# An audio tower on one core: router logits taken from the raw residual stream instead of the normalised one

## The chip, the cores and the metric

The kernel runs on one core of a Trainium2 chip. The time is the device time of one launch in microseconds (us). The engines are TensorE (PE, with its weight loads as PEld), VectorE (DVE), ScalarE (ACT), GpSimd (POOL) and SyncE (SP, here a DMA queue). Each engine takes its own instructions in the order written; they wait for one another on semaphores. A PSUM bank (`ps[:, b, :]`) holds 128 x 512 float32.

## The reference, cut to what matters

```python
proj = einsum('bpf,fd->bpd', patches, W) + b            # 64 x 10 patches of 256, D = 128
h = (proj - mean) * rsqrt(var + 1e-3) * gamma + beta
h = h + attention(layernorm(h))                         # 8 heads, 10 keys, distance bias, out_proj
x2 = layernorm(h)                                       # (h - m) / sqrt(v + 1e-5)
router_logits = x2 @ router_w.T                         # 16 experts
top_vals, top_idx = top_k(router_logits, 2)
weights = softmax(top_vals)
out = h + sum over the two experts of weight * ((silu(x2 @ wg) * (x2 @ wu)) @ wd)
```

There are 640 tokens, so 5 tiles of 128 tokens; two neighbouring patches of all 64 sequences make one tile. Everything is float32.

## The kernel before, in words

**Embedding and keys.** The input `xw`, the constants with all small weights (`cst`, from `table_dram`, on ACT's queue, line 412) and the expert weights (`expW`, SP's queue) are loaded. PE projects the patches (lines 846 to 851), DVE and POOL normalise (lines 562 to 599; the powers are on POOL, line 369), PE transposes the normalised tiles (`xn`, line 859) behind a train of empty matmuls (`keep_clock`, line 837) and makes keys, queries and values (lines 869 to 875). POOL adds the output bias to the stream (`hb`, line 376).

**Attention, per tile i.** DVE multiplies queries with keys (`multiply`, line 632; POOL does tile 4, line 381). PE sums over the head dimension (`scores`, line 877), ACT copies (`take_scores`), PE transposes (`scores_T`, line 899). DVE subtracts the maximum (`minus_max`), ACT takes the exponent (`exponent`, line 435), DVE divides (`softmax`) and multiplies with the values (`weigh`, line 654). PE sums over keys by ten transposes (`sum_keys`, line 905), ACT copies the heads (`take_heads`, line 439), and PE multiplies them with the output projection on top of the residual (`project`, line 915); `stream_ps(t)` is the raw stream, in PSUM.

**Routing, per tile.** DVE takes mean and variance (`stream_stats`, line 660). ACT makes the inverse deviation by Ln and Exp and writes the normalised row into `pay` (`normalised`, line 444, five instructions). PE transposes that row (`normal_T`), ACT copies it (`take_normal`), PE multiplies with the router weights (`logits`, line 927). DVE finds the two largest logits and one-hot rows and copies the row for the second expert (`route`, line 666). ACT makes the exponent and its sum with 1 (`odds`). PE counts ranks (`ranks`, line 931) from a running sum `cum` that DVE keeps. DVE makes the two weights, then the two row numbers in the dispatch buffer (`slots`, line 679). POOL scatters the two copies of the tile to `disp` (line 387, ten indirect DMAs in all).

**Experts.** PE counts the tokens of each expert (line 983), runs `keep_clock(16, FREED)`, which is 32 empty matmul instructions (line 986), and waits for the copies of the stream `h2` (line 498) and the weights. SP waits until all ten scatters have landed (line 327) and loads the first four blocks of rows (`xs`, line 329). Then 17 blocks are transposed (`rows_T`, line 993), multiplied (line 997 on) and scattered (line 392) or combined, and the sum is written.

**What sets the order.** The order on each engine is written out by hand: lists of these helpers for PE (lines 941 to 986), ACT (lines 471 to 499) and DVE (lines 697 to 730). An engine that waits in one helper holds up all helpers behind it. A float32 matmul is two PE instructions (a pair), a transpose one.

Of the kernel before, what the change touches and what calls it, by code (L numbers as in the profile page):

```python
# [14 lines left out]
P = 128  # L15
B = 64
# [40 lines left out]
C_BQKV = C_WROUTE + E  # L57
# [25 lines left out]
def audio_tower(nc, first, rows_d, gb, t_head, table, toks, expert_w, out):  # L83
    with ExitStack() as ctx:
# [32 lines left out]
        qT = sb("qT", [P, P])  # L117
# [14 lines left out]
        x2T = sb("x2T", [P, T, P])  # L132
# [3 lines left out]
        cum = sb("cum", [P, T, TOPK, E])  # L136
        chosen = sb("chosen", [1, E])
        ed = sb("ed", [P, T])
# [75 lines left out]
        x2T_ps = sem("x2T_ps")  # L214
        x2T_ready = sem("x2T_ready")
        lg_ps = sem("lg_ps")
        top_ready = sem("top_ready")
        ed_made = sem("ed_made")
        ed_ready = sem("ed_ready")
        oh_ready = sem("oh_ready")  # L220
        cum_ready = sem("cum_ready")
# [37 lines left out]
        FREED = 7  # L259
# [12 lines left out]

        def filled(t):

            return (cst[:, C_EBASE:C_EBASE + TOPK * E].rearrange("p (j e) -> p j e", j=TOPK) if t == 0
                    else cum[:, t - 1, :, :])
# [20 lines left out]
        def stream_ps(t):  # L297

            return ps[:, SCORES[t], 3 * P:3 * P + D]
# [59 lines left out]
        def _(pool):  # L359
# [48 lines left out]
        def _(act):  # L408
# [16 lines left out]
            nc.scalar.copy(qT[:, :], ps[:, QUERIES + 1, 0:P]).then_inc(q_ready, 1)  # L425
# [17 lines left out]

            def normalised(t):
# [4 lines left out]
                act.wait_ge(al, 3 * t + 1)  # L449
                nc.scalar.activation(rstd[:, t:t + 1], lnv[:, t:t + 1], ACT.Exp, scale=-0.5).then_inc(al, 1)  # L450
                act.wait_ge(al, 3 * t + 2)
                nc.scalar.activation(nmr[:, t:t + 1], negm[:, t:t + 1], ACT.Copy,
                                     scale=rstd[:, t:t + 1]).then_inc(al, 1)
                act.wait_ge(al, 3 * t + 3)
# [3 lines left out]
            def take_normal(t):  # L458
                act.wait_ge(x2T_ps, t + 1)
                nc.scalar.copy(x2T[:, t, :], ps[:, ROUTE, 0:P]).then_inc(x2T_ready, 1)  # L460

            def odds(t):

                act.wait_ge(top_ready, t + 1)
                nc.scalar.activation(ed[:, t:t + 1], top[:, t, 0:1], ACT.Exp, bias=top[:, t, 1:2],
                                     scale=-1.0).then_inc(ed_made, 1)
                act.wait_ge(ed_made, t + 1)
                nc.scalar.activation(ed1[:, t:t + 1], ed[:, t:t + 1], ACT.Identity,
                                     bias=ones[:, 0:1]).then_inc(ed_ready, 1)
# [17 lines left out]
            odds(1)  # L487
            normalised(2)
            take_heads(4)
            take_normal(2)  # L490
            odds(2)
            for t in range(3, T):
                normalised(t)
                take_normal(t)
                odds(t)
            for t in range(T):
                act.wait_ge(slot_ready, t + 1)
                nc.scalar.copy(h2[:, t, :], stream_ps(t)).then_inc(h2_ready, 1)
# [44 lines left out]
        def _(dve):  # L543
# [122 lines left out]
            def route(i):  # L666
# [9 lines left out]
                dve.wait_ge(x2_ready, i + 1)  # L676
                nc.vector.tensor_copy(pay[:, 1, i, 0:D], pay[:, 0, i, 0:D])

            def slots(t):

                dve.wait_ge(oh_ready, t + 1)
                if t >= 1:
                    dve.wait_ge(cum_ready, t)
# [5 lines left out]
                rank = ps[:, SCORES[t], 2 * P:2 * P + TOPK * E].rearrange("p (j e) -> p j e", j=TOPK)  # L689
# [7 lines left out]
            for i in range(3):  # L697
                multiply(i, 0, S // 2)
                multiply(i, S // 2, S)
            minus_max(0)  # L700
            multiply(3, 0, S // 2)
            softmax(0)
            multiply(3, S // 2, S)
# [17 lines left out]
            stream_stats(2)  # L721
            route(1)
            slots(1)
# [387 lines left out]
```

## Time and profile before

| what | value |
|---|---|
| runs | 106.55, 106.61, 107.25 us; median 106.61 |
| the profiled execution | 107.21 us, of which the span of the profile is 105.4 us |
| PE, PEld busy | 88.4 us (84%), 72.7 us (69%) |
| DVE, ACT, POOL busy | 68.0 us (65%), 33.3 us (32%), 31.7 us (30%) |
| mean granted clock of TensorE | 0.937 |

The span runs from the first to the last instruction; the remaining 1.8 us lie outside it. Times in rows are us from the span's start. A row of a timeline gives start, duration, engine, line, operation, output and inputs with their shapes, count, and in brackets the idle time before it with the one who ended it. A pair's end is modelled, since matmuls are pipelined. The granted clock is 1.00 at 2.4 GHz and 0.50 at 1.2 GHz.

### The profile page before, as it was taken

To read this page: it belongs to the slowest core of one execution; us is meant where nothing else is said; L and a number is where in the kernel's file an instruction comes from. 1 tells how busy PE (TensorE), PEld (TensorE's weight loads), DVE (VectorE), ACT (ScalarE), POOL (GpSimd) and SP (SyncE) were. 2 spreads that over 40 slices of the span, in tenths; PEclk is the share of its full clock that TensorE was granted. 3 is DMA by queue.
4 is the path that set the end of the run, shared out by engine and by line. 5 is a ranking of instruction groups with operands and counts; after the bars stand their busy time and mean duration, and the time that the engine had idled before them with its cause. 6 is when DMAs were issued, how large, how long until landed. Compare 5 with 4: busy or idle time off the path is not lost.

```text
span 105.4 us, 1939 instructions
## 1 busy us (share of the span) xinstructions
PE 88.4 (84%) x570; PEld 72.7 (69%) x571; DVE 68.0 (65%) x237; ACT 33.3 (32%) x125; POOL 31.7 (30%) x35
## 2 busy tenths in 40 slices
PE   5999984999999969488535999999999999999700
PEld 5998962788889859277333999466766767599600
DVE  2049999595988886884653560066777878785630
ACT  0500021440111252836764610444344343331000
POOL 5004372190000000074457330003556575630000
PEclk9999999999999999999985557999999999999995
DMA  2854999999999998000110113222323111006005
GB/s 42 263 214 201 402 404 388 408 305 354 420 415 443 426 384 258 7 25 29 51 51 26 32 51 82 62 63 51 76 55 81 55 39 35 20 30 234 21 0 124
DMA packets 7645, 17.45 MB, mean 166 GB/s; under 512 B 916, under 2 KB 5147, under 8 KB 7126
## 3 DMA queue, kind: packets, MB, share of 16 engines
q1 hardware_dynamic: 6276, 15.09, 39.8%
q0 software_dynamic: 736, 1.23, 3.7%
q10 hardware_dynamic: 626, 1.04, 3.1%
q8 instruction: 4, 0.07, 0.3%
q14 instruction: 3, 0.02, 0.1%
HBM read 9.78 MB, written 7.87 MB: 168 GB/s over the span
## 4 chain that ended last, share of the span: by engine, by line
PE 53%; DVE 10%; ACT 9%; issue 9%; POOL 8%; DMA 6%; POOLq 1%; DVEq 1%
PE ps L895 11%; PE ps L838 9%; PE ps L997 7%; POOL ybuf L392 6%; PE ps L911 5%; DMA yb<-ybuf 4%; PE ps L1010 2%; PE ps L863 2%; DMA ybuf<-ys,yi 2%; PE ps L871 2%; PE ps L929 2%; ACT pay L455 2%; PE ps L888 2%; PE ps L850 2%; POOL rstd L369 2%
## 5 line engine op out<-in xcount | busy, mean ns | idle before, releaser
L392 POOL DMA_INDIRECT ybuf<-ys,yi x13 | 12.8, 983 | 18.7 <-DVE ys L775 11.7
L387 POOL DMA_INDIRECT disp<-pay,slot x10 | 9.8, 980 | 28.4 <-DVE slot L694 26.8
L997 PE MATMUL ps<-expW,xsT 128*128 (+1 forms) x34 | 17.5, 600 | 0.4 <-issue 0.2
L838 PE MATMUL ps<-zeros 128*128 128x128 f32 x86 | 14.6, 347 | 1.3 <-DVE zeros L556 1.3
L838 PEld LDWEIGHTS ps<-zeros 128*128 128x128 f32 x86 | 14.1, 259 | 1.0 <-DVE zeros L556 1.0
L763 DVE TENSOR_TENSOR hid<-sg,ps 128x256 f32<-128x256 f32 x17 | 7.2, 421 | 9.6 <-ACT sg L510 8.9
L895 PE MATMUL ps<-prod,cst 128*80 128x128 f32 x100 | 13.0, 276 | 0.0
L895 PEld LDWEIGHTS ps<-prod,cst 128*80 128x80 f32 x100 | 11.1, 150 | 0.8 <-issue 0.8
L1010 PE MATMUL ps<-expW,hidT 128*128 (+1 forms) x68 | 10.4, 275 | 0.0
L504 ACT COPY xsT<-ps 128x128 f32<-128x128 f32 x17 | 4.5, 266 | 18.4 <-PE ps L993 18.4
L1003 PEld LDWEIGHTS ps<-cst,hid 128*128 128x128 f32 x34 | 4.7, 142 | 8.1 <-issue 6.8
L1010 PEld LDWEIGHTS ps<-expW,hidT 128*128 128x128 f32 x68 | 8.9, 192 | 0.0
L768 DVE COPY hidT<-ps 128x256 f32<-128x256 f32 x17 | 7.2, 424 | 1.2 <-PE ps L1003 1.2
L283 DVE TENSOR_TENSOR prodv<-v,ps 128x1280 f32<-128x1280 f32 x5 | 7.4, 1478 | 0.1
L267 DVE TENSOR_TENSOR prod<-ps,kT 128x640 f32<-128x640 f32 x8 | 6.1, 817 | 1.1 <-PE ps L872 1.1
L510 ACT ACTIVATE sg<-ps 128x256 f32<-128x256 f32 x17 | 6.6, 387 | 0.4 <-PE ps L997 0.2
L1003 PE MATMUL ps<-cst,hid 128*128 128x128 f32 x34 | 6.5, 274 | 0.1
L911 PE MATMUL ps<-cst,prodv 128*128 128x128 f32 x50 | 6.3, 274 | 0.0
L369 POOL TENSOR_TENSOR rstd<-mve,cst 128x3 f32<-128x3 f32 (+1 forms) x4 | 3.2, 800 | 9.8 <-DVE mve L574 7.3
L997 PEld LDWEIGHTS ps<-expW,xsT 128*128 128x128 f32 x34 | 5.1, 190 | 1.3 <-issue 0.9
L911 PEld LDWEIGHTS ps<-cst,prodv 128*128 128x128 f32 x50 | 5.7, 145 | 0.0
L420 ACT COPY xnT<-ps 128x256 f32<-128x256 f32 x3 | 1.1, 373 | 12.5 <-PE ps L859 12.5
(132 smaller groups left out, 147.7 us busy)
## 6 DMA issues: line engine op xcount, KB each, us to landing
expW<-expert_w_dram SPq DMA_DIRECT2D x4, 1536.0 KB, 24.9
disp<-blank SPq DMA_DIRECT2D x1, 5240.0 KB, 17.3
xs<-disp SPq DMA_DIRECT2D x17, 65.5 KB, 1.8
cst<-table_dram ACTq DMA_DIRECT2D x1, 663.0 KB, 5.8
ybuf<-zeros SPq DMA_DIRECT2D x1, 640.0 KB, 28.9
xw<-first_dram SPq DMA_DIRECT2D x1, 480.0 KB, 3.5
yb<-ybuf SPq DMA_DIRECT2D x1, 384.0 KB, 3.7
iota<-toks_dram SPq DMA_DIRECT2D x1, 320.0 KB, 28.5
```

Of the source, the lines that this page charges most:

```text
L283: return engine.tensor_tensor(prodv[:, i % 3, :].rearrange("p (n d) -> p n d", d=DH), v[:, :].rearrange("p (n d) -> p n d", d=DH), weights ...
L387: nc.gpsimd.indirect_dma_start(out=disp, out_offset=bass.IndirectOffsetOnAxis(ap=slot[:, t, j:j + 1], axis=0), in_=pay[:, j, t, :], in_off ...
L392: nc.gpsimd.indirect_dma_start(out=ybuf, out_offset=bass.IndirectOffsetOnAxis(ap=yi[:, u:u + 1], axis=0), in_=ys[:, u, :], in_offset=None, ...
L510: nc.scalar.activation(sg[:, b, :], ps[:, GATE[b], 0:F], ACT.Silu).then_inc(sg_ready, 1)
L763: nc.vector.tensor_tensor(hid[:, b % 2, :], sg[:, b, :], ps[:, GATE[b], F:2 * F], ALU.mult).then_inc(hid_ready, 1)
L768: nc.vector.tensor_copy(hidT[:, b, :, :].rearrange("p c s -> p (c s)"), ps[:, HID_T, 0:F]).then_inc(hidT_ready, 1)
L838: mm(ps[:, bank, 0:P], zeros[:, :], zeros[:, :], start=True, stop=True)
L895: last = mm(o, cst[:, w:w + S * H], prod[:, i, k * P:(k + 1) * P], start=False, stop=(k == S - 1))
L911: last = mm(ps[:, HEADS[i % 2], 0:P], prodv[:, i % 3, k * P:(k + 1) * P], ident, is_transpose=True, start=(k == 0), stop=(k == S - 1))
L997: mm(ps[:, GATE[b], :], xsT[:, b, :], expW[:, bass.ds(w * WROW, 2 * F)], start=True, stop=True).then_inc(g_ps, 1)
L1003: last = nc.tensor.transpose(ps[:, HID_T, c * P:(c + 1) * P], hid[:, b, c * P:(c + 1) * P], ident)
L1010: last = mm(ps[:, RESULT[b], 0:D], hidT[:, b, c, :], expW[:, bass.ds(w * WROW + (2 * F + c * D), D)], start=(c == 0), stop=(c == 1))
```

## The change

The logits no longer wait for the normalised row. Router weights `wrc` are centred once over D (so that the mean of a row drops out), and `wor` is the output projection times `wrc`. The logits of a tile are then the transposed residual times `wrc` plus the heads times `wor`. They lack the factor 1/deviation, which does not change which two are largest; the gap between the two enters the weights' exponent with that factor as its scale. The weights come from Exp and Ln on ACT: with e the exponent of the gap, the first is exp(-ln(1 + e)), the second e times that. The table gets 128 more columns. `normal_T`, `take_normal`, `odds` and the running sum `cum` go; ranks are summed by PE over the one-hot tiles so far, in one place of PSUM that each tile must leave before the next. The residual is transposed during attention (`residual_T`). POOL takes over the products of tile 3 and the copy for the second expert. The copy `h2` moves into `normalised`, the raw stream moves into the banks of the heads, so that `sum_keys(i)` waits for `h2` of tile i-2. The order on PE, ACT and DVE is written anew.

```diff
+        C_WBACK = C_WROUTE + E
+        C_BQKV = C_WBACK + D
...
-        FREED = 7
+        FREED = 6
+        ON_DVE = 3
...
         def stream_ps(t):
-            return ps[:, SCORES[t], 3 * P:3 * P + D]
+            return ps[:, HEADS[t % 2], P:P + D]
+        def ranks_ps():
+            return ps[:, ROUTE, 0:TOPK * E]
...
# POOL
-            products(nc.gpsimd, T - 1, qT[:, :]).then_inc(prod_ready, 1)
+            for i in range(ON_DVE, T):
+                products(nc.gpsimd, i, qT[:, (i - ON_DVE) * P:(i - ON_DVE + 1) * P]).then_inc(prod_ready, 1)
             pool.wait_ge(s_filled, 16)
             for t in range(T):
+                pool.wait_ge(x2_ready, t + 1)
+                nc.gpsimd.tensor_copy(pay[:, 1, t, 0:D], pay[:, 0, t, 0:D]).then_inc(twin_ready, 1)
+                pool.wait_ge(w_ready, t + 1)
                 pool.wait_ge(slot_ready, t + 1)
                 for j in range(TOPK):
+                    if j == 1:
+                        pool.wait_ge(twin_ready, t + 1)
                     nc.gpsimd.indirect_dma_start(
...
# ACT
+            nc.scalar.activation(rs[:, :], routeW, ACT.Copy, scale=-1.0 / D).then_inc(rs_ready, 1)
+            act.wait_ge(wrc_ps, 1)
+            nc.scalar.copy(wrc[:, :], ps[:, IDLE, 2 * P:2 * P + E]).then_inc(wrc_ready, 1)
+            act.wait_ge(wor_ps, 1)
+            nc.scalar.copy(wor[:, :], ps[:, IDLE, 3 * P:3 * P + E]).then_inc(wor_ready, 1)
...
+            def take_residual():
+                act.wait_ge(hbT_ps, 1)
+                nc.scalar.copy(hbT[:, 0:4, :].rearrange("p t b -> p (t b)"), ps[:, HEADS[0], :])
+                nc.scalar.copy(hbT[:, 4, :], ps[:, HEADS[1], 2 * P:3 * P]).then_inc(hbT_ready, 1)
             def normalised(t):
                 act.wait_ge(stats_ready, t + 1)
...
                 nc.scalar.activation(nmr[:, t:t + 1], negm[:, t:t + 1], ACT.Copy,
                                      scale=rstd[:, t:t + 1]).then_inc(al, 1)
+                nc.scalar.activation(ed[:, t:t + 1], gap[:, t:t + 1], ACT.Exp,
+                                     scale=rstd[:, t:t + 1]).then_inc(al, 1)
+                act.wait_ge(al, 6 * t + 3)
                 nc.scalar.activation(pay[:, 0, t, 0:D], stream_ps(t), ACT.Identity,
                                      bias=nmr[:, t:t + 1], scale=rstd[:, t:t + 1]).then_inc(x2_ready, 1)
+                act.wait_ge(al, 6 * t + 4)
+                nc.scalar.activation(ed1[:, t:t + 1], ed[:, t:t + 1], ACT.Ln, bias=ones[:, 0:1]).then_inc(al, 1)
+                nc.scalar.copy(h2[:, t, :], stream_ps(t)).then_inc(h2_ready, 1)
+                act.wait_ge(al, 6 * t + 5)
+                nc.scalar.activation(pay[:, 0, t, D + 1:D + 2], ed1[:, t:t + 1], ACT.Exp, scale=-1.0).then_inc(al, 1)
+                act.wait_ge(al, 6 * t + 6)
+                nc.scalar.activation(pay[:, 1, t, D + 1:D + 2], ed[:, t:t + 1], ACT.Copy,
+                                     scale=pay[:, 0, t, D + 1:D + 2]).then_inc(w_ready, 1)
-            for i in range(3):
-                take_scores(i)
-                exponent(i)
+            take_scores(0)
+            exponent(0)
+            take_scores(1)
+            take_residual()
+            exponent(1)
+            take_scores(2)
+            exponent(2)
             take_heads(0)
             take_scores(3)
+            normalised(0)
             take_heads(1)
             exponent(3)
-            normalised(0)
-            take_normal(0)
             take_scores(4)
+            normalised(1)
             take_heads(2)
-            odds(0)
             exponent(4)
-            normalised(1)
-            take_normal(1)
+            normalised(2)
             take_heads(3)
...
+            normalised(3)
             take_heads(4)
...
+            normalised(4)
...
# DVE, route and slots
-                dve.wait_ge(x2_ready, i + 1)
-                nc.vector.tensor_copy(pay[:, 1, i, 0:D], pay[:, 0, i, 0:D])
+                nc.vector.tensor_tensor(gap[:, i:i + 1], top[:, i, 1:2], top[:, i, 0:1], ALU.subtract)
...
-                nc.vector.tensor_tensor(cum[:, t, :, :], filled(t), oh[:, t, :, :], ALU.add).then_inc(cum_ready, 1)
-                dve.wait_ge(ed_ready, t + 1)
-                need(mark(nc.vector.reciprocal(pay[:, 0, t, D + 1:D + 2], ed1[:, t:t + 1])))
-                nc.vector.tensor_tensor(pay[:, 1, t, D + 1:D + 2], ed[:, t:t + 1], pay[:, 0, t, D + 1:D + 2], ALU.mult)
...
             softmax(2)
+            weigh(2)
+            route(0)
             stream_stats(0)
-            weigh(2)
             minus_max(3)
-            stream_stats(1)
             softmax(3)
             weigh(3)
-            route(0)
+            route(1)
+            stream_stats(1)
+            slots(0)
             minus_max(4)
-            slots(0)
             softmax(4)
             weigh(4)
+            route(2)
             stream_stats(2)
-            route(1)
             slots(1)
+            route(3)
             stream_stats(3)
-            route(2)
+            slots(2)
+            slots(3)
+            route(4)
             stream_stats(4)
-            slots(2)
...
+            slots(4)
...
# PE
-            keep_clock(19)
+            keep_clock(15)
             pe.wait_ge(in_table, 16)
+            mm(ps[:, IDLE, 2 * P:2 * P + E], ident, routeW, start=True, stop=False)
+            pe.wait_ge(rs_ready, 1)
+            mm(ps[:, IDLE, 2 * P:2 * P + E], ones[:, :], rs[:, :], start=False, stop=True).then_inc(wrc_ps, 1)
+            pe.wait_ge(wrc_ready, 1)
+            mm(ps[:, IDLE, 3 * P:3 * P + E], cst[:, C_WBACK:C_WBACK + D], wrc[:, :],
+               start=True, stop=True).then_inc(wor_ps, 1)
+            pe.wait_ge(wor_ready, 1)
+            keep_clock(4)
...
             def sum_keys(i):
                 pe.wait_ge(wv_ready, i + 1)
-                if i >= 2:
-                    pe.wait_ge(oT_ready, i - 1)
+                if i < 2:
+                    pe.wait_ge(hbT_ready, 1)
+                else:
+                    pe.wait_ge(h2_ready, i - 1)
...
+            def logits(i):
+                mm(logits_ps(i), hbT[:, i, :], wrc[:, :], start=True, stop=False)
+                pe.wait_ge(oT_ready, i + 1)
+                mm(logits_ps(i), oT[:, i, :], wor[:, :], start=False, stop=True).then_inc(lg_ps, 1)
             def project(i):
-                if i == 0:
-                    pe.wait_ge(hb_ready, 1)
                 mm(stream_ps(i), ident, hb[:, i, :], start=True, stop=False)
-                pe.wait_ge(oT_ready, i + 1)
                 mm(stream_ps(i), oT[:, i, :], outW, start=False, stop=True).then_inc(a_ps, 1)
...
             def ranks(i):
+                if i >= 1:
+                    pe.wait_ge(slot_ready, i)
+                mm(ranks_ps(), cst[:, C_ONE:C_ONE + P], cst[:, C_EBASE:C_EBASE + TOPK * E], start=True, stop=False)
+                for t in range(i):
+                    mm(ranks_ps(), cst[:, C_ONE:C_ONE + P], oh[:, t, :, :].rearrange("p j e -> p (j e)"),
+                       start=False, stop=False)
                 pe.wait_ge(oh_ready, i + 1)
...
             scores(1, 2, S)
+            residual_T()
             scores(2, 0, 2)
...
             scores(3, 6, S)
+            logits(0)
             project(0)
-            sum_keys(1)
             scores(4, 0, 2)
             scores_T(3)
+            sum_keys(1)
+            scores(4, 2, 6)
+            logits(1)
             project(1)
-            scores(4, 2, 5)
-            normal_T(0)
-            scores(4, 5, 8)
-            logits(0)
-            scores(4, 8, S)
+            ranks(0)
+            scores(4, 6, S)
             sum_keys(2)
             scores_T(4)
-            ranks(0)
+            logits(2)
             project(2)
-            normal_T(1)
-            logits(1)
+            ranks(1)
             sum_keys(3)
+            logits(3)
             project(3)
-            ranks(1)
+            ranks(2)
             sum_keys(4)
-            normal_T(2)
-            logits(2)
+            ranks(3)
+            logits(4)
             project(4)
-            ranks(2)
...
+            ranks(4)
+            pe.wait_ge(slot_ready, T)
+            for t in range(T):
+                last = mm(ps[:, ROUTE, P:P + TOPK * E], cst[:, C_ONE:C_ONE + P],
+                          oh[:, t, :, :].rearrange("p j e -> p (j e)"), start=(t == 0), stop=(t == T - 1))
             last.then_inc(cnt_ps, 1)
             keep_clock(16, FREED)
```

## Rows read from the trace of the kernel before

**Rows 1.** The chain that ended last, in order of time: start, us, what.
```profile
34.79 0.22 PE ps L921 x2
35.02 1.09 PE ps L911 x10
...
58.26 0.43 PE ps L938 x2
...
59.51 6.23 PE ps L838 x32
65.73 0.23 PE ps L993
```

**Rows 2.** Timeline of SP's queue, 60 to 66.5 us.
```profile
63.23 1.87 SPq L329 DMA_DIRECT2D xs<-disp  x4
```

**Rows 3.** DMA issues: form, KB each, median us from issue to landing.
```profile
xs<-disp SPq DMA_DIRECT2D x17, 65.5 KB, 1.8
cst<-table_dram ACTq DMA_DIRECT2D x1, 663.0 KB, 5.8
```

**Rows 4.** Timeline of POOL: a power, the products of tile 4, the last scatters.
```profile
8.96 0.88 POOL L369 TENSOR_TENSOR rstd<-mve,cst 128x3 f32<-128x3 f32 x1 [6.89 <-DVE mve L574]
...
20.62 2.92 POOL L267 TENSOR_TENSOR prod<-qT,kT 128x1280 f32<-128x1280 f32 x1 [4.06 <-ACT qT L425]
...
59.47 0.96 POOL L387 DMA_INDIRECT disp<-pay,slot  x1 [1.80 <-DVE slot L694]
60.73 0.96 POOL L387 DMA_INDIRECT disp<-pay,slot  x1 [0.30 <-issue]
```

**Rows 5.** Stretches: length, busy PE, PEld, DVE, ACT, POOL, granted clock, DMA share, GB/s.
```profile
51.00:52.00 1.00, 0.40 (x4) 0.29 (x3) 0.90 (x7) 0.93 (x5) 0.00 (x0) 1.00 0.21 67
...
53.00:54.00 1.00, 0.23 (x2) 0.13 (x2) 0.66 (x5) 0.48 (x2) 0.70 (x2) 1.00 0.20 67
54.00:55.00 1.00, 0.64 (x4) 0.52 (x4) 0.73 (x6) 0.93 (x6) 0.51 (x1) 0.76 0.01 0
...
64.00:65.00 1.00, 1.00 (x7) 1.00 (x7) 0.00 (x0) 0.00 (x0) 0.00 (x0) 0.62 0.42 103
```

**Rows 6.** Timeline of ACT, 42 to 52 us.
```profile
42.58 0.29 ACT L468 ACTIVATE ed<-ed,ones 128x1 f32<-128x1 f32 x1
42.78 0.22 ACT L437 ACTIVATE ps<-ps 128x80 f32<-128x80 f32 x1
...
46.57 0.37 ACT L441 ACTIVATE oT<-ps,cst 128x128 f32<-128x128 f32 x1 [1.62 <-PE ps L911]
46.84 0.28 ACT L465 ACTIVATE ed<-top 128x1 f32<-128x1 f32 x1
...
50.76 0.28 ACT L447 ACTIVATE lnv<-mv,eps 128x1 f32<-128x1 f32 x1
...
51.07 0.20 ACT L450 ACTIVATE rstd<-lnv 128x1 f32<-128x1 f32 x1
51.31 0.29 ACT L452 ACTIVATE nmr<-negm,rstd 128x1 f32<-128x1 f32 x1
51.64 0.46 ACT L455 ACTIVATE pay<-ps,nmr,rstd 128x128 f32<-128x128 f32 x1
```

**Rows 7.** Timeline of DVE, 43 to 47 us.
```profile
43.57 0.23 DVE L649 TENSOR_REDUCE den<-ps 128x8 f32<-128x80 f32 x1
...
44.35 1.49 DVE L283 TENSOR_TENSOR prodv<-v,ps 128x1280 f32<-128x1280 f32 x1
45.76 0.29 DVE L663 BATCH_NORM_STATS2 stats<-ps 128x6 f32<-128x128 f32 x1
...
46.19 0.15 DVE L670 MAX8 top<-ps 128x8 f32<-128x16 f32 x1
...
46.77 0.28 DVE L677 COPY pay<-pay 128x128 f32<-128x128 f32 x1
```

**Rows 8.** Timeline of PE, the last two transposes of the normalised input.
```profile
16.70 0.58 PE L859 MATMUL ps<-cst,xn 128*128 128x128 f32 x2 [1.30 <-DVE xn L598]
```

More of the change, by code:

```diff
@@ L135, in audio_tower @@
         oh = sb("oh", [P, T, TOPK, E])
-        cum = sb("cum", [P, T, TOPK, E])
+        count0 = sb("count0", [1, E])
         chosen = sb("chosen", [1, E])
+        gap = sb("gap", [P, T])
         ed = sb("ed", [P, T])
@@ L424, in _ @@
             act.wait_ge(qk_ps, 2)
-            nc.scalar.copy(qT[:, :], ps[:, QUERIES + 1, 0:P]).then_inc(q_ready, 1)
+            nc.scalar.copy(qT[:, :], ps[:, QUERIES + 1, 0:2 * P]).then_inc(q_ready, 1)
             act.wait_ge(v_ps, 1)
@@ L455, in normalised @@
+                act.wait_ge(al, 6 * t + 3)
                 nc.scalar.activation(pay[:, 0, t, 0:D], stream_ps(t), ACT.Identity,
                                      bias=nmr[:, t:t + 1], scale=rstd[:, t:t + 1]).then_inc(x2_ready, 1)
[L458 to L469, printed above, removed]
@@ L695, in slots @@
                                             AX_X, ALU.add).then_inc(slot_ready, 1)
-            for i in range(3):
+            for i in range(ON_DVE):
                 multiply(i, 0, S // 2)
@@ L709, in _ @@
             softmax(2)
+            weigh(2)
+            route(0)
             stream_stats(0)
-            weigh(2)
             minus_max(3)
-            stream_stats(1)
             softmax(3)
             weigh(3)
-            route(0)
+            route(1)
+            stream_stats(1)
+            slots(0)
             minus_max(4)
-            slots(0)
             softmax(4)
             weigh(4)
+            route(2)
             stream_stats(2)
-            route(1)
             slots(1)
+            route(3)
             stream_stats(3)
-            route(2)
+            slots(2)
+            slots(3)
+            route(4)
             stream_stats(4)
-            slots(2)
-            for t in range(3, T):
-                route(t)
-                slots(t)
+            slots(4)
             dve.wait_ge(cnt_ps, 1)
-            cnt = ps[0:1, ROUTE, P + 2 * E:P + 3 * E]
-            need(mark(nc.vector.tensor_tensor(chosen[:, :], cnt, cst[0:1, C_EBASE:C_EBASE + E], ALU.subtract)))
+            cnt = ps[0:1, ROUTE, P:P + TOPK * E]
+            need(mark(nc.vector.tensor_copy(count0[:, :], cnt[:, 0:E])))
+            need(mark(nc.vector.tensor_tensor(chosen[:, :], count0[:, :], cnt[:, E:TOPK * E], ALU.add)))
             need(mark(nc.vector.tensor_tensor(ovm[:, :, :], chosen[:, :].unsqueeze(2).broadcast_to([1, E, MAXB - 1]),
@@ L868, in _ @@
             pe.wait_ge(xnT_odd, 2)
-            for part, bank in ((1, KEYS), (0, QUERIES)):
+            for part, bank, n in ((1, KEYS, 8), (0, QUERIES, 2 * ON_DVE)):
                 w = cst[:, C_WQKV + part * D:C_WQKV + (part + 1) * D]
-                mm(ps[:, bank, :], w, xnT[:, 0:8, 0, :], start=(part == 1), stop=True)
-                mm(ps[:, bank + 1, 0:TOK - 512], w, xnT[:, 8:S, 0, :], start=(part == 1), stop=True).then_inc(qk_ps, 1)
+                mm(ps[:, bank, 0:n * B], w, xnT[:, 0:n, 0, :], start=(part == 1), stop=True)
+                mm(ps[:, bank + 1, 0:TOK - n * B], w, xnT[:, n:S, 0, :], start=(part == 1), stop=True).then_inc(qk_ps, 1)
             for k in range(S):
@@ L903, in scores_T, with residual_T @@
                                     cst[0:S * H, C_ID:C_ID + S * H]).then_inc(scores_ps, 1)
+            def residual_T():
+                pe.wait_ge(q_ready, 1)
+                pe.wait_ge(hb_ready, 1)
+                for t in range(4):
+                    nc.tensor.transpose(ps[:, HEADS[0], t * P:(t + 1) * P], hb[:, t, :], ident)
+                nc.tensor.transpose(ps[:, HEADS[1], 2 * P:3 * P], hb[:, 4, :], ident).then_inc(hbT_ps, 1)
             def sum_keys(i):
                 pe.wait_ge(wv_ready, i + 1)
-                if i >= 2:
-                    pe.wait_ge(oT_ready, i - 1)
+                if i < 2:
+                    pe.wait_ge(hbT_ready, 1)
+                else:
+                    pe.wait_ge(h2_ready, i - 1)
                 for k in range(S):
@@ L952, in _ @@
             scores(3, 6, S)
+            logits(0)
             project(0)
-            sum_keys(1)
             scores(4, 0, 2)
             scores_T(3)
+            sum_keys(1)
+            scores(4, 2, 6)
+            logits(1)
             project(1)
-            scores(4, 2, 5)
-            normal_T(0)
-            scores(4, 5, 8)
-            logits(0)
-            scores(4, 8, S)
+            ranks(0)
+            scores(4, 6, S)
             sum_keys(2)
             scores_T(4)
-            ranks(0)
+            logits(2)
             project(2)
-            normal_T(1)
-            logits(1)
+            ranks(1)
             sum_keys(3)
+            logits(3)
             project(3)
-            ranks(1)
+            ranks(2)
             sum_keys(4)
-            normal_T(2)
-            logits(2)
+            ranks(3)
+            logits(4)
             project(4)
-            ranks(2)
-            for t in range(3, T):
-                normal_T(t)
-                logits(t)
-                ranks(t)
-            pe.wait_ge(cum_ready, T)
-            for j in range(TOPK):
-                last = mm(ps[:, ROUTE, P + 2 * E:P + 3 * E], cst[:, C_ONE:C_ONE + P], filled(T)[:, j, :],
-                          start=(j == 0), stop=(j == TOPK - 1))
+            ranks(4)
[3 more added lines that the diff above has]
+                          oh[:, t, :, :].rearrange("p j e -> p (j e)"), start=(t == 0), stop=(t == T - 1))
             last.then_inc(cnt_ps, 1)
```

72 lines of the change are left out of this document (25 added, 47 removed).

## The prediction

> **What bounds the kernel now.** I read the chain that ended last first, then the stretches with the granted clock, then the order on each engine. In the chain PE is the bound up to the sum of keys of tile 1 (35.02). After that short steps of ACT, DVE and PE alternate, and from 59.51 to 65.73 the chain is the train of empty matmuls, 6.23 us, with the first transpose of the experts' rows right behind it [rows 1]. The other way to that point is nearly as long: the last scatter starts at 60.73 [rows 4], SP takes the landing of all ten and issues the row loads at 63.23, 2.5 us later [rows 2], and a load lands 1.8 us after its issue [rows 3], at about 65.0 to 65.5. So two things decide when the experts begin: the second scatter of tile 4, and the end of the train. Behind that point nothing is changed, so the time is the old one plus what this point moves. The train is slow because the clock is: 1.00 up to 54.5, 0.50 until about 64.75 [rows 5]. It fell behind a stretch in which PE was busy 0.40 and 0.23 of a microsecond; it rose only well inside the train.
>
> **The change part by part.**
>
> *Start.* Three pairs with small tables (0.22 each [rows 1]) and two round trips to ACT (some 0.4 each: a landing and a short copy) come in front of the transposes, about 1.5 us; the empty matmuls stay 19, four of them moved behind. Of that, 1.30 is idle time that DVE's last tiles end at 16.70 [rows 8]. I take nothing; it can cost 0.2, without that cover 1.5. The table grows from 663 to 728 KB, by 5.8 us per 663 KB [rows 3] 0.6 us later. The first power on POOL needs it, but is released by DVE at 8.96 [rows 4], so it was there before: I take nothing, at most 0.6. SP's fills and expert weights wait for the table too and start 0.6 later, long before their use.
>
> *Products of tile 3 to POOL.* Two products at 2.92 us [rows 4] from 20.7 end at 26.6; the scores of tile 3 come in the last few us before 35. DVE loses work where PE is the bound. Nothing.
>
> *More PE work in attention.* Five transposes at 0.109 (1.09 for ten) and two pairs for logits(0) at 0.22 [rows 1] put project(0), which ended at 35.01, at 36.0. The logits land near 35.6; DVE's route takes 0.58 (46.19 to 46.77) plus the gap at about 0.09, statistics 0.43, or 0.52 to their result [rows 7]. Statistics of tile 0 are ready at 36.75.
>
> *The new block on ACT.* normalised now holds ACT for all the weights. From its start: rstd at 0.31, nmr at 0.55 [rows 6]; the exponent of the gap at 0.75, as a one-element step with a pointer holds ACT 0.20 (42.58 to 42.78); the row at 0.95; its hold is not shown, so between 0.27 (the heads' copy, 46.57 to 46.84) and its own 0.46. I take 0.36. Then Ln at 1.31, h2 at 1.49, second Exp at 1.65, last product at 1.88: result at 2.17, ACT free at 2.08. With the bounds 1.99 to 2.18 free. The Trainium skill (ScalarE: Activation LUTs, What ACT_TABLE_LOAD costs) prices an activation at 186 ns plus 0.833 per element plus 93 per pointer, with an overlap of 93; by that the row's hold is an estimated 0.39 and the five blocks together cost 0.15 more. The trace's 0.37 for the heads with one pointer agrees within 0.02.
>
> *What queues behind it.* normalised(0) stands before take_heads(1) and exponent(3), normalised(1) before take_heads(2) and exponent(4), and so on. So every tile goes round one loop: ACT block, heads, exponent, DVE's softmax and weigh, route, statistics, next block. For tiles 1 and 2: 2.08 + 0.27 + 0.25 (exponent, 0.22 and a wait) [rows 6] + 0.78 (43.57 to 44.35) + 1.41 (44.35 to 45.76) + 0.67 + 0.52 [rows 7] = 6.0. Statistics at 42.75 and 48.75. For tiles 3 and 4 softmax is out of the loop: 2.08 + 0.40 heads + 0.40 logits (one pair and its landing) + 0.67 + 0.52 = 4.1. Statistics at 52.85 and 56.95. The last weight is ready at 59.1, the scatters start 0.3 and 1.56 later (1.26 apart [rows 4]): 60.7, where the old one is 60.73. At full clock, then, everything removed (transpose, copy, logits behind the row, odds, reciprocal) is paid back by the in-order block: change zero. POOL's copy lies between row and weights, 0.76 us apart; it costs between nothing and 0.88 (the power of three columns [rows 4]), I take 0.35, hidden.
>
> *The clock.* In this loop PE waits. logits(2) needs heads 2, behind normalised(1): idle from about 42.8 to 45.2. After 2.5 us of work (logits, project, ranks, sum of keys 3) it waits for heads 3, behind normalised(2): 47.9 to 51.2, nothing at all. Before, a lighter drought made the clock fall [rows 5]; I expect 0.50 from about 51. What is left for PE then is a queue without gaps: logits 3 one pair, project 3 two, ranks(2) four, sum of keys 4 ten transposes (five pairs), ranks(3) five, logits 4 two, project 4 two, ranks(4) six (the new sums over all earlier one-hots): 27 pairs. A pair is 0.43 at the low rate against 0.22 [rows 1]: 11.6 us, to 62.8, where at the high rate ACT's loop hides it. Landing 0.3, slots 0.5, then 0.3 and 1.26 for POOL: last scatter 65.2, 4.5 later than 60.73.
>
> *Sum.* Around its own span the profiled execution has 1.8 us, 107.21 in all, 0.6 over the median 106.61. On its own time the forecast is 111.7, on the median 106.61 + 4.5 = **111.1**. Inside this case: if the rate comes back near 58, behind the sum of keys, project 4 ends near 59.9, and 0.5 + 2.2 + 0.3 + 1.26 put the last scatter at 64.2: 110.0, with errors 109.5. If it stays low into the train, five count pairs (2.15) from 63.6 and 6.23 of train [rows 1] end at 72.0, 6.3 behind 65.73: 112.9, with errors 113.3. So its own range is 109.5 to 113.3.
>
> **The rivals.**
>
> *The clock holds.* The 2.5 us between the droughts may suffice. Then last scatter and start stay: 60.7 against 60.73, plus 0.1 for errors, **106.7**. For it: before, it outlived a microsecond with PE busy only 0.40 [rows 5]. Against it: two droughts, each longer than the one before the old fall.
>
> *It falls but is back at once.* Only logits 3 and project 3 are slow, three pairs at 0.21 more, 0.65, and half a block around them: **107.6**. The Trainium skill (TensorE: Matmul & The Clock Gate, Part 1) calls the ramp's penalty less than 1% of a typical kernel, which would be an estimated 107.7 at most. Rows speak against it here: the old train alone took 6.23 for 32 instructions that need 3.5 at 0.109 [rows 1].
>
> *Faster, by the ACT block.* If pieces overlap better than the rows allow and the block holds ACT 1.7 instead of 2.08, all five loops shrink by 0.38, 1.9 us in all; PE's second drought is shorter too and the clock holds. The last scatter starts near 58.8 and the train, at full rate, ends before the rows land: **104.7**. It decides from a block under 1.85, since five times 0.23 is the 1.1 us that can be told. Against it: four of the steps wait for the one before, and those waits are in the rows.
>
> *A late start.* The chain of round trips before the transposes comes out over 2.1 us long instead of 1.5, and the clock drops there: **108.2**.
>
> **How the numbers follow.** About 1%, 1.1 us, is what a measurement of this kernel can tell from no change. Forecast 0.58, clock holds 0.20, back at once 0.08, faster 0.10, late start 0.04. Faster: 0.10. Within 1%: holds 0.18, and half of back at once, 0.04: 0.22. Slower: the rest, 0.68. The range from 106.2 to 113.4 holds the forecast, the first two rivals but for some errors, and leaves the faster one out.
>
> **What would show it.** Right: five normalised blocks of about 2.1 us with the heads' copy right behind each; PE idle for some 2.4 and 3.3 us before logits(2) and logits(3); granted clock 0.50 from about 51; the last scatter of disp near 65; statistics near 42.8, 48.8, 53. Wrong: clock 1.00 through 50 to 58, the last scatter before 61.5, or row transposes of the experts starting before 67.

## The result, and the profile of the kernel after

| | before | after |
|---|---|---|
| median of 4 runs | 106.93 us (106.55 to 111.25) | 112.42 us (112.29 to 113.53) |
| profiled execution, its span | 107.21, 105.4 us | 112.33, 110.1 us |
| mean granted clock | 0.937 | 0.878 |

The ratio is 1.055, with a 95% interval of 1.045 to 1.065; it leaves disturbed runs of either kernel out, as all ratios below do (here the 111.25 of the kernel before, without which its median is 106.61 as above). The kernel is slower, by 5.1 us between the two profiled executions. The forecast was 111.1 us, in a range of its own from 109.5 to 113.3, with a chance of 0.68 for slower.

The head of the page, with the busy time of each engine and the granted clock in 40 slices of 2.75 us:

```profile
PE 96.2 (87%) x612; PEld 82.6 (75%) x613; DVE 64.6 (59%) x221; ACT 34.1 (31%) x135; POOL 36.1 (33%) x41
...
PEclk9999999999999999755555555899999999999995
```

PE is busy 7.8 us longer than before, DVE 3.4 us shorter; the digit 5 stands in eight slices on end, some 22 us. The stretches of the kernel after, read as [rows 5] are, show where it began and ended:

```profile
42.00:43.00 1.00, 0.00 (x0) 0.00 (x0) 0.66 (x4) 0.97 (x6) 0.00 (x0) 1.00 0.12 36
43.00:44.00 1.00, 0.00 (x0) 0.00 (x0) 0.00 (x0) 0.97 (x5) 0.77 (x1) 1.00 0.00 0
44.00:45.00 1.00, 0.59 (x5) 0.59 (x6) 0.45 (x2) 0.49 (x3) 0.70 (x2) 1.00 0.03 8
45.00:46.00 1.00, 1.00 (x11) 1.00 (x10) 0.93 (x2) 0.00 (x0) 1.00 (x2) 0.80 0.20 67
...
49.00:50.00 1.00, 0.00 (x0) 0.00 (x0) 0.00 (x0) 0.97 (x6) 0.94 (x1) 0.50 0.00 0
...
69.00:70.00 1.00, 1.00 (x9) 1.00 (x8) 0.00 (x0) 0.00 (x0) 0.00 (x0) 0.76 0.51 123
```

From 42 to 44 PE does nothing while ACT is busy 0.97. The clock is 1.00 there and still 1.00 from 44 to 45, where PE has work again. A mean of 0.80 between 45 and 46 means 0.6 of it at 1.00, so it fell near 45.6. From 49 to 50 there is the same picture again, at 0.50. The rise is near 69.5, by the mean of 0.76 in that stretch. Before, the clock was low from 54.5 to about 64.75 [rows 5].

The timeline of ACT shows the block of tile 0 with the heads' copy of the next tile right behind it, then the start of tile 1's block and the heads' copy behind that one, which is the copy that PE waits for in its first drought:

```profile
35.96 0.29 ACT L472 ACTIVATE lnv<-mv,eps 128x1 f32<-128x1 f32 x1 [1.36 <-DVE mv L679]
...
36.91 0.44 ACT L482 ACTIVATE pay<-ps,nmr,rstd 128x128 f32<-128x128 f32 x1
37.26 0.28 ACT L485 ACTIVATE ed<-ed,ones 128x1 f32<-128x1 f32 x1
...
37.82 0.30 ACT L490 ACTIVATE pay<-ed,pay 128x1 f32<-128x1 f32 x1
38.02 0.35 ACT L461 ACTIVATE oT<-ps,cst 128x128 f32<-128x128 f32 x1
...
41.95 0.29 ACT L472 ACTIVATE lnv<-mv,eps 128x1 f32<-128x1 f32 x1 [1.01 <-DVE mv L679]
...
44.01 0.35 ACT L461 ACTIVATE oT<-ps,cst 128x128 f32<-128x128 f32 x1
```

The block of tile 0 holds ACT from 35.96 to 38.02, that of tile 1 from 41.95 to 44.01. The timeline of PE has first the last transposes of the normalised input (L874), for comparison with [rows 8]. Then it has what follows from the blocks: the two droughts before the second logits pair (L944) of tiles 2 and 3, the last sum of ranks, the count (L1002), the train (L845) and the experts' first transposes (L1012), which answer to the last line of [rows 1]:

```profile
15.90 0.58 PE L874 MATMUL ps<-cst,xn 128*128 128x128 f32 x2 [0.44 <-DVE xn L613]
...
44.41 0.40 PE L944 MATMUL ps<-wor,oT 128*128 128x16 f32 x2 [2.44 <-ACT oT L461]
...
50.40 0.61 PE L944 MATMUL ps<-wor,oT 128*128 128x16 f32 x2 [1.83 <-ACT oT L461]
...
61.41 0.61 PE L960 MATMUL ps<-oh,cst 128*128 128x32 f32 x2
62.66 2.34 PE L1002 MATMUL ps<-oh,cst 128*128 128x32 f32 x10 [0.64 <-DVE slot L702]
64.82 6.04 PE L845 MATMUL ps<-zeros 128*128 128x128 f32 x32
70.69 0.38 PE L1012 MATMUL ps<-cst,xs 128*128 128x128 f32 x2
```

The chain that ended last runs through the same work (start, us, what):

```profile
53.60 2.19 PE ps L936 x10
...
59.89 1.71 PE ps L957 x8
61.60 0.44 PE ps L960 x2
...
62.66 2.34 PE ps L1002 x10
65.00 5.85 PE ps L845 x32
70.86 0.12 PE ps L1012
```

From 50.40 to 62.04 this chain is PE without a gap, all of it at the low rate, and the train is its last link. The other way to the experts' rows, through POOL and SP, was done sooner. POOL's copies and last scatters, which answer to [rows 4]:

```profile
45.70 0.31 POOL L396 COPY pay<-pay 128x128 f32<-128x128 f32 x1
...
63.39 0.98 POOL L402 DMA_INDIRECT disp<-pay,slot  x1 [1.44 <-DVE slot L702]
64.67 0.95 POOL L402 DMA_INDIRECT disp<-pay,slot  x1 [0.30 <-issue]
```

And SP's row loads, which answer to [rows 2]:

```profile
66.96 1.76 SPq L338 DMA_DIRECT2D xs<-disp  x4
```

A load lands some 1.8 us after its issue [rows 3], so the first is there at about 68.8, two microseconds before the train lets PE go. In sum: the experts begin at 70.86, where they began at 65.73 [rows 1], 5.1 us later; behind that point the span is 0.4 shorter than before, and what lies around the span is 0.4 longer.

### The profile page after: what moved, and what is told of

Its sections match the earlier page's. It is cut to its first block, busy times and chain, and to the rows that moved or that the text cites. A ratio compares the mean times of both kernels' runs of the same rounds, so it can differ in the third digit from the quotient of the medians.

```text
span 110.1 us, 2027 instructions
## 1 busy us (share of the span) xinstructions
PE 96.2 (87%) x612; PEld 82.6 (75%) x613; DVE 64.6 (59%) x221; ACT 34.1 (31%) x135; POOL 36.1 (33%) x41
## 4 chain that ended last, share of the span: by engine, by line
PE 40%; DVE 21%; DMA 9%; issue 9%; ACT 8%; POOL 7%; DVEq 1%; POOLq 1%; ACTq 0%
PE ps L1016 6%; POOL ybuf L407 6%; DVE prodv L288 5%; PE ps L845 5%; PE ps L910 5%; DMA gbo<-gb_dram 4%; PE ps L957 3%; DMA yb<-ybuf 3%; PE ps L1002 2%; PE ps L1029 2%; PE ps L878 2%; PE ps L936 2%; DMA ybuf<-ys,yi 2%; PE ps L886 2%; POOL rstd L378 1%
## 5 line engine op out<-in xcount | busy, mean ns | idle before, releaser
L845 PE MATMUL ps<-zeros 128*128 128x128 f32 x86 | 14.3, 340 | 1.6 <-DVE zeros L571 1.3
L402 POOL DMA_INDIRECT disp<-pay,slot x10 | 9.9, 990 | 16.4 <-DVE slot L702 11.6
L845 PEld LDWEIGHTS ps<-zeros 128*128 128x128 f32 x86 | 13.8, 253 | 1.4 <-DVE zeros L571 1.0
L936 PE MATMUL ps<-cst,prodv 128*128 128x128 f32 x50 | 8.5, 333 | 0.0
L936 PEld LDWEIGHTS ps<-cst,prodv 128*128 128x128 f32 x50 | 7.7, 182 | 0.0
L277 POOL TENSOR_TENSOR prod<-qT,kT 128x1280 f32<-128x1280 f32 x2 | 5.8, 2901 | 4.2 <-ACT qT L445 4.2
L944 PE MATMUL ps<-wor,oT 128*128 128x16 f32 x10 | 2.4, 313 | 4.4 <-ACT oT L461 4.3
```

The source lines that it names most:

```text
L402: nc.gpsimd.indirect_dma_start(out=disp, out_offset=bass.IndirectOffsetOnAxis(ap=slot[:, t, j:j + 1], axis=0), in_=pay[:, j, t, :], in_off ...
L845: mm(ps[:, bank, 0:P], zeros[:, :], zeros[:, :], start=True, stop=True)
L936: last = mm(ps[:, HEADS[i % 2], 0:P], prodv[:, i % 3, k * P:(k + 1) * P], ident, is_transpose=True, start=(k == 0), stop=(k == S - 1))
```

## The experiments

The theory was: the block on ACT makes two droughts of PE; these lower the clock; at the low rate PE's queue of 27 pairs sets the end, and at the full rate it would not. The rival was that the new work costs this by itself, in the block, in the sums of ranks or in the train, whatever the clock. None of the kernels below changes what is computed.

**Empty matmuls in the two droughts.** PE runs them where it waited, before the heads of tiles 2 and 3.

```diff
             def logits(i):
                 mm(logits_ps(i), hbT[:, i, :], wrc[:, :], start=True, stop=False)
+                if i in (2, 3):
+                    keep_clock((10, 13)[i - 2])
                 pe.wait_ge(oT_ready, i + 1)
```

> Only empty matmuls are added, 10 in logits(2) and 13 in logits(3), in front of the wait for the heads. Theory (the droughts make the clock fall, and half rate is the whole loss): the granted clock stays 1.00 through 42 to 60, the second scatter of tile 4 starts near 60.1 instead of 64.67, the train runs in 3.5 us and the rows of the experts start at 64 to 65 instead of 70.9, time 105.8 to 107.0. Rival (the added PE work of the rank sums and of the residual costs the time, whatever the clock): no change, 112 or more.

Measured: 106.93 us (ratio to before 1.002, from 0.997 to 1.006). Two stretches come first, and behind the scatters the two rows of PE that answer to the train and the experts' first transposes:

```profile
50.00:51.00 1.00, 0.95 (x9) 0.76 (x7) 0.00 (x0) 0.97 (x6) 0.80 (x1) 1.00 0.00 0
...
60.00:62.00 2.00, 2.00 (x12) 2.00 (x11) 1.81 (x9) 0.73 (x2) 1.63 (x2) 0.52 0.10 34
```

The last two scatters, by POOL's timeline:

```profile
59.69 0.98 POOL L402 DMA_INDIRECT disp<-pay,slot  x1 [0.17 <-issue]
60.98 0.96 POOL L402 DMA_INDIRECT disp<-pay,slot  x1 [0.30 <-issue]
```

```profile
59.38 5.45 PE L845 MATMUL ps<-zeros 128*128 128x128 f32 x32
65.20 0.77 PE L1014 MATMUL ps<-cst,xs 128*128 128x128 f32 x2 [0.38 <-DMA xs<-disp]
```

The clock is 1.00 until about 60.1, and the last scatter starts at 60.98, where the forecast for a clock that holds had 60.7. So the low rate makes the whole difference from the old kernel as it was: with nothing taken out and work added, 5.5 us are back. Two parts of the expectation missed. The last scatter was to start near 60.1: from 54.27 on POOL is the bound here, with two scatters and its copy in 2.71 us a tile. And the train was to take 3.5 us, not 5.45, because the clock falls all the same, only later, inside the train. That costs nothing, because the train is early enough and PE now waits for the rows (0.38).

**The heads ahead of the block on ACT.** The same instructions in another order; the droughts go for want of a cause.

```diff
             take_heads(0)
             take_scores(3)
-            normalised(0)
             take_heads(1)
             exponent(3)
+            normalised(0)
             take_scores(4)
-            normalised(1)
             take_heads(2)
             exponent(4)
-            normalised(2)
+            normalised(1)
             take_heads(3)
-            normalised(3)
+            normalised(2)
             take_heads(4)
+            normalised(3)
             normalised(4)
```

> ACT's list alone is reordered: take_heads(t+1) and exponent(t+2) stand before normalised(t). Theory (the block of 2.1 us in front of the heads makes the loop): the loops of tiles 1 to 4 shrink from 6.0, 6.0, 4.1, 4.1 to about 4.6, 4.6, 3.0, 3.0, PE has no drought over 1.5 us, the clock holds, the last scatter starts near 56.5, rows near 61, time 101.8 to 103.5; if the clock falls all the same, last scatter near 59.5 and 106 to 108. Rival (the block is long, not misplaced; ACT's total work sets the pace): last scatter not before 62, time over 110.

Measured: 103.10 us (ratio 0.967, from 0.959 to 0.975). The first scatters of the last two tiles, and the very last, by POOL's timeline:

```profile
53.16 0.98 POOL L402 DMA_INDIRECT disp<-pay,slot  x1 [0.17 <-issue]
...
55.87 0.98 POOL L402 DMA_INDIRECT disp<-pay,slot  x1 [0.17 <-issue]
57.16 1.06 POOL L402 DMA_INDIRECT disp<-pay,slot  x1 [0.30 <-issue]
```

The middle blocks start 3.7 and 3.4 us after the one before, not 6.0. The droughts are gone (PE's longest wait between them is 0.68 us). Against the expectation the clock did not hold to the end; it fell near 54.2. POOL is the bound from 47.75 on: two scatters and a copy take 2.71 us a tile and wait for nothing but the issue. The last one is 7.5 us earlier than in the kernel after, and 3.6 earlier than before [rows 4]. With four list entries moved, the change is 3% faster than the old kernel instead of 5% slower.

**The running sum back on DVE.** `cum` and its wait stand again, and a tile's ranks take two pairs instead of up to six.

```diff
-                mm(ranks_ps(), cst[:, C_ONE:C_ONE + P], cst[:, C_EBASE:C_EBASE + TOPK * E], start=True, stop=False)
-                for t in range(i):
-                    mm(ranks_ps(), cst[:, C_ONE:C_ONE + P], oh[:, t, :, :]...
+                if i >= 1:
+                    pe.wait_ge(cum_ready, i)
+                mm(ranks_ps(), cst[:, C_ONE:C_ONE + P], filled(i)..., start=True, stop=False)
...
+                if t >= 1:
+                    dve.wait_ge(cum_ready, t)
+                nc.vector.tensor_tensor(cum[:, t, :, :], filled(t), oh[:, t, :, :], ALU.add).then_inc(cum_ready, 1)
```

> The rank sums over all earlier one-hots are undone: DVE keeps the running sum again and ranks(i) is two pairs. Nine pairs leave PE's queue. Theory: the clock falls as in the changed kernel, the queue is 9 x 0.43 = 3.9 us shorter, ACT's last block takes over as the late one, last scatter near 62.0 to 62.5, the train ends 3 to 3.6 us earlier, time 108.6 to 109.6. If rank sums were not on the path: 112. If they were the whole loss: 107 or less.

Measured: 109.30 us (ratio 1.026, from 1.010 to 1.042). The last scatter, by POOL's timeline:

```profile
62.04 0.95 POOL L409 DMA_INDIRECT disp<-pay,slot  x1 [0.30 <-issue]
```

The clock falls here too, near 46.5, and the last scatter starts at 62.04 instead of 64.67. So the added pairs of `ranks` make 3.1 of the 5.5 us at the low rate. That they cost next to nothing at the full rate is argued, not tried by itself: the run with the droughts filled has all of them and is as fast as the old kernel.

**No train.** The chain says that the train is the last link; this takes it out.

```diff
             last.then_inc(cnt_ps, 1)
-            keep_clock(16, FREED)
```

> The train of 32 empty matmuls in front of the experts is taken out of the changed kernel. Theory (the train ends last, 2 us behind the landed rows): row transposes start near 69.0 instead of 70.86, at the low rate, which then costs 1 to 3 us in the first blocks until the clock rises: time 111.3 to 113.5, within 1% of the changed kernel. Rival (the scatters end last, the train is hidden): rows start at 70.9 as before, and the lost clock makes it over 113.5.

Measured: 112.85 us (ratio 1.061, from 1.043 to 1.079), no gain. PE's timeline:

```profile
69.39 0.87 PE L1011 MATMUL ps<-cst,xs 128*128 128x128 f32 x2 [4.00 <-DMA xs<-disp]
70.19 2.07 PE L1015 MATMUL ps<-expW,xsT 128*128 128x512 f32 x2
```

The rows come 1.5 us earlier than the train let them in, but the first block takes 2.07 where the kernel after has 1.12 for the same instructions, and the clock is 0.50 until about 74. The last link of the chain was worth nothing: what it takes it gives back behind itself.

**The second expert's copy back on DVE,** on top of the order with heads first, since POOL was the bound there.

```diff
-                pool.wait_ge(x2_ready, t + 1)
-                nc.gpsimd.tensor_copy(pay[:, 1, t, 0:D], pay[:, 0, t, 0:D]).then_inc(twin_ready, 1)
...
+                dve.wait_ge(x2_ready, t + 1)
+                nc.vector.tensor_copy(pay[:, 1, t, 0:D], pay[:, 0, t, 0:D]).then_inc(twin_ready, 1)
```

> The run with the heads first, and the copy for the second expert on DVE again (behind slots(t), not in route). In the run with the heads first POOL's scatters of tiles 1 to 4 follow one another every 2.71 us, of which 2.25 is the pair and 0.46 the copy with its gaps, so POOL sets the end there. Theory: without the copy the tiles follow every 2.5 us, the last scatter starts 0.6 earlier, near 56.5; the train ended 0.4 after the rows there and still does, so the time falls by 0 to 0.5, to 102.6 to 103.1. If the copy were hidden on POOL: no change of the last scatter.

Measured: 103.45 us (ratio 0.963, from 0.957 to 0.970), a miss: no gain that can be told from the run without it. The scatters did come closer, 2.55 us a tile, and the last started at 56.73. But PE's timeline has the train end at 60.35 (55.30 and 5.05) and a new wait behind it:

```profile
60.97 0.30 PE L1012 MATMUL ps<-cst,xs 128*128 128x128 f32 x1 [0.62 <-DMA xs<-disp]
62.65 0.33 PE L1012 MATMUL ps<-cst,xs 128*128 128x128 f32 x1 [1.37 <-DMA xs<-disp]
```

The first transpose is 0.8 earlier than with heads first alone (61.73 there), the second waits for its own rows, and the gain is gone. The first four loads took 1.8 to 3.2 us to land in this execution, against 1.8 to 2.0 with heads first alone. Why they took longer is open; so it is not shown either that the place of the copy is worth nothing.

**The same with five empty matmuls ahead of the last ranks.**

```diff
             project(4)
+            keep_clock(5)
             ranks(4)
```

> As the run with the copy on DVE, with five empty matmuls between project(4) and ranks(4), where the run with the heads first lost the clock at 54.2 behind a stretch of rank matmuls of 32 columns. Theory: the clock stays 1.00 or falls later, the train takes 3.5 to 5 us, the rows start when they have landed, near 61.0, time 101.9 to 102.7. If the clock falls all the same, the train starts 1 us later and the time is 103 or more.

Measured: 102.61 us (ratio 0.959, from 0.952 to 0.966), the best of all; it beats both kernels. The clock falls near 55.6 and is back near 59.0. PE's timeline has the rows right behind the train, both at once:

```profile
55.40 5.45 PE L845 MATMUL ps<-zeros 128*128 128x128 f32 x32
60.69 0.64 PE L1013 MATMUL ps<-cst,xs 128*128 128x128 f32 x2
```

Against the run before it this is 0.8 us in the medians, and the intervals overlap. Between the two traced executions it is 1.4 us, of which 0.6 is there at the last transposes of the normalised input already (16.07 against 16.69), far ahead of the five matmuls, and the first four loads landed in 1.9 to 2.7 us instead of 1.8 to 3.2. So it is not shown that the five matmuls made any of it.

**The old kernel with its clock held.** If the low rate is the price, the old kernel pays some of it too, from 54.5 [rows 5].

```diff
             for t in range(3, T):
+                keep_clock(3, FREED)
                 normal_T(t)
+                keep_clock(1, FREED)
                 logits(t)
+                keep_clock(3, FREED)
                 ranks(t)
```

> The kernel before, with 3, 1 and 3 empty matmuls in front of normal_T, logits and ranks of tiles 3 and 4, where PE waits. Theory: the fall of the clock at 54.5 is what cost the kernel before its last tile and its train; with the clock kept the last scatter starts near 59.5 instead of 60.73, the train takes 3.5 instead of 6.23, rows start at 64 to 64.4, time 105.0 to 106.0. If the clock cost it nothing: 106.6 to 107.

Measured: 107.53 us in the median (105.67 to 113.87; ratio 0.996, from 0.990 to 1.003), a miss. The trace is of an execution of 107.27 us. Its train on PE, and then two stretches:

```profile
58.03 3.82 PE L838 MATMUL ps<-zeros 128*128 128x128 f32 x32
64.53 0.87 PE L996 MATMUL ps<-cst,xs 128*128 128x128 f32 x2 [2.68 <-DMA xs<-disp]
65.33 2.07 PE L1000 MATMUL ps<-expW,xsT 128*128 128x512 f32 x2
```

```profile
62.00:64.00 2.00, 0.00 (x0) 0.00 (x0) 0.00 (x0) 0.00 (x0) 0.00 (x0) 1.00 0.30 67
64.00:66.00 2.00, 1.47 (x3) 0.87 (x4) 0.00 (x0) 0.72 (x4) 0.00 (x0) 0.61 0.32 72
```

The clock holds through the routing and the last scatter starts at 59.80, 0.9 earlier than [rows 4]. But at the full rate the same 32 matmuls last 3.82 us instead of 6.23, end at 61.85, and PE is idle until the rows come. The clock then falls near 64.4, and the first expert block runs at the low rate. The fastest run, 105.67, lies where it was expected. Its mean granted clock was 0.986, against 0.968 in the traced execution, so less of it ran at the low rate; where is not known, as it has no trace.

**The same with a train half as long again.** This tells whether the short train was the cause.

```diff
-            keep_clock(16, FREED)
+            keep_clock(24, FREED)
```

> The kernel before with the empties of the last run in its waits, and 24 instead of 16 empty matmuls in the train, so that at the high rate (0.218 each) the train ends near 63.3 instead of 61.8, shortly before the rows land. Theory: the fall of the clock at 64 in the last run came from PE's idle time behind a train that had become too short, and gave the gain back; now the clock stays 1.00 from 50 into the experts, rows start near 64.3 and the time is 104.8 to 105.9. If the clock falls all the same or the gain is not there: 106.5 or more.

Measured: 106.01 us in the median (105.09 to 106.99; ratio 0.984, from 0.978 to 0.990), just above what was expected. The ratio rests on two runs, 105.11 and 105.09, with a mean granted clock of 0.988 and 0.985; the other two, 106.99 and 106.90, had 0.976. The last scatter by POOL's timeline, and PE's timeline, of the execution of 105.11 us:

```profile
59.27 0.96 POOL L387 DMA_INDIRECT disp<-pay,slot  x1 [0.30 <-issue]
```

```profile
57.50 5.60 PE L838 MATMUL ps<-zeros 128*128 128x128 f32 x48
63.87 0.50 PE L996 MATMUL ps<-cst,xs 128*128 128x128 f32 x2 [0.77 <-DMA xs<-disp]
64.53 1.13 PE L1000 MATMUL ps<-expW,xsT 128*128 128x512 f32 x2 [0.15 <-ACT xsT L504]
```

The clock is 1.00 in every stretch from 56 to 66, the first block takes 1.13, and the last scatter starts at 59.27. So the short train was the cause, and the old kernel, too, carried some lost clock: 1.6% by the ratio of those two runs. Between the two traced executions it is 2.1 us, of which 0.7 lies in an earlier start (16.02 against 16.70 at the last transposes of the normalised input).

## Why the prediction was right, step by step

*The block on ACT: right.* It holds ACT 2.06 us (2.08 were forecast) and its result is there at 2.16 (2.17). The term without a row, the hold of the row of 128, is 0.35 (37.26 less 36.91) for 0.36. The Trainium skill (ScalarE: Activation LUTs, What ACT_TABLE_LOAD costs) led to an estimated 0.39 for it; the row is 0.04 below that. The rival with a block of 1.7 is out.

*The loops: right for tiles 1 and 2, where ACT sets them.* Blocks start at 35.96, 41.95 and 47.94, so 5.99 us each for 6.0. The next two took 4.70 and 7.57 for 4.1 and 4.1: there PE's queue at the low rate sets them, as the paragraph on the clock had it. With the clock held they are 4.25 and 4.1.

*The two droughts: right in place, the first right in length, the second not.* PE is idle for 2.44 and 1.83 us ahead of L944 where 2.4 and 3.3 stood. The second is shorter, since PE's work ahead of it was slow already.

*The clock: right that it falls, wrong when.* I had it outlive the first drought and fall near 51. It fell near 45.6, behind the first, so the 2.5 us of work between the two did not decide anything. This cost next to nothing: up to 50.4 ACT sets the pace, whatever PE's rate. That the wrong moment did no harm to the sum is luck, as the prediction gave no reason for it. The moment is not fixed either: an execution of the same kernel with a mean clock of 0.919, where the traced one has 0.878, took 112.29 us for 112.33, though it spent an estimated 9 us less at the low rate (0.041 x 2 x 110.1). So not every microsecond at the low rate is paid for; which ones it saved is not known, as it has no trace. On the rival that the clock holds, with 0.20: in all three traces with this drought left in (the kernel after, the running sum on DVE, no train) the clock fell 1.2 to 2.0 us behind it. For the rival there was one more row in the old kernel: PE had been idle for 1.35 us up to 44.32, and the clock stood at 1.00 for ten more.

```profile
44.32 0.33 PE L925 MATMUL ps<-cst,pay 128*128 128x128 f32 x1 [1.35 <-ACT pay L455]
```

*The queue of 27 pairs: right.* 11.6 us were forecast; from 50.40 to 62.04 it is 11.64. It began 0.8 earlier than forecast (50.4 for 51.2), and with it the last scatter: 64.67 for 65.2. The 0.8 is not the change's doing, but chance in this execution: it is there at the first block already (35.96 for 36.75), and the run with the droughts filled, whose code up to there is the same, has 36.72. It is there at the last transposes of the normalised input, too: these start anywhere from 15.90 to 16.69 in the traces with the change, and from 16.02 to 16.70 in those without.

*The start: right that it is hidden.* The last transposes of the normalised input wait for DVE (0.44), not for the new pairs or the round trips. *POOL's copy: right,* 0.31 for 0.35, and hidden here. It came on the path as soon as the clock held: with the droughts filled as with heads first, POOL's last tiles follow at 2.71 us, copy included, and wait for nothing but the issue.

*The sum: the term that was mis-sized is the end of routing.* I let the time follow the last scatter, 4.5 later, and kept the train at the low rate as an inner case of 72.0. That case came: count pairs of 2.34 and a train of 5.85 follow the slots, and the rows begin at 70.86, 5.1 later than before, while the scatter alone is 3.9 later and its rows would have been there two microseconds sooner. Without the 0.8 of the start it would have been 71.7. So 112.4 came instead of 111.1, inside the forecast's own range; for the profiled execution it is 112.33 instead of 111.7, and there the early start hides 0.8 of the miss. The run without a train shows why this could not be read from the chain alone: the rows 1.5 us earlier were worth nothing at half rate.

*"At full clock, change zero": right against the old kernel as it was (ratio 1.002 with the droughts filled), but not like for like.* With its own clock held the old kernel's last scatter starts at 59.27, against 60.98. Of these 1.7 us, 0.6 is a later start, by PE's timeline of the run with the droughts filled and of the old kernel with the long train:

```profile
16.66 0.58 PE L874 MATMUL ps<-cst,xn 128*128 128x128 f32 x2 [0.81 <-DVE xn L613]
```

```profile
16.02 0.58 PE L859 MATMUL ps<-cst,xn 128*128 128x128 f32 x2 [1.30 <-DVE xn L598]
```

So the change costs some 1.1 us there even at the full rate. The forecast had compared a loop at the full rate with rows that were partly at the low one.

*The rival that it is back at once: out.* The clock was low from 45.6 to 69.5, and this makes 5%, 112.42 against 106.93 with the droughts filled. The Trainium skill (TensorE: Matmul & The Clock Gate, Part 1) puts the ramp's penalty under 1% of a typical kernel. That sentence is about the warm-up at the start of a kernel, so it does not price a fall in the middle of one, as the prediction took it to do; what the warm-up costs in this kernel no run here shows.

## What to carry to other kernels

When a block of one engine's list grows, look at what stands behind it in that list and who waits there: the same block, moved behind the short copies that PE needed, turned 5% slower into 3% faster. A wait of an engine that is not the bound is not free if that engine's rate depends on its being busy: price the work behind the wait at both rates, up to the next place where another engine sets the time. And a filler that ends a chain is tested by removing it, since the chain can't show what it buys; when the clock in front of it changes, its length has to be set anew.

## What was not expected of the hardware

The clock fell behind 2.4 us in which PE did nothing (41.98 to 44.41), but some 1.2 us after PE had work again. In the old kernel with the short train it stood at 1.00 through 62 to 64, with no matmul at all, and fell near 64.4 as the experts began. In both cases the price fell on the work behind the gap, not on the gap.

With heads first it fell near 54.2, among the count pairs, and with the droughts filled near 60.1, in the train. PE's last wait before each was 0.64 us, between the matmuls of 32 columns of ranks and count; the fall came 0.5 and 1.9 us behind it. The stretches show PE busy 1.76 of the 2 us up to 60. I could not tell from the busy time beforehand that it would fall there; what did it in these two places was not tried by itself.
